# One jump moved to the end of TensorE's program, waits written in another order, banks claimed one at a time, and a redrawn list of steps

### What is the reference?

```python
# layer 0: 16 heads of 16, scale and shift from a condition
ada = silu(cond) @ Wada.T + bada                 # gamma1, gamma2, scale1, scale2, shift1, shift2
h = ln(x) * (scale1 + 1) + shift1
q, k, v = h @ Wqkv.T + bias                      # q and k normalised to length 1, q times a scale per head
x = x + (softmax(q k.T + attn_bias) v @ Wproj.T + bproj) * gamma1
x = x + (gelu((ln(x) * (scale2 + 1) + shift2) @ Wfc1.T + bfc1) @ Wfc2.T + bfc2) * gamma2
# layer 1: 4 heads of 64, rms norm scaled by the condition, q and k normalised, rotary positions, mask
q, k, v = (rms_norm(x) * (cond @ norm_w.T + 1)) @ qkv_w.T
x = x + softmax(mask(rope(q) rope(k).T)) v @ out_w.T
```

### Which lines change?

Four things change; the arithmetic stays.

1. `AFTER_SCORES` is gone. Both bodies now walk the list to its end, so that the jump over the bias body stands behind TensorE's last product.
2. In some places two or three waits of one step are written in another order.
3. `max_scores` claims its second bank just ahead of the first product that writes it, not ahead of the whole step. The tables `sums0` and `rsums1` wait once for their own two reductions, not after each.
4. The list is redrawn: the same 427 steps in another order. `busy` stays at 20 steps.

The core of the diff:

```diff
-busy:0 silu busy:1 const_sel busy:2 busy:3 busy:4 busy:5 const_v stats0:0 split_wqkv0:0 norm0:0 ada
+busy:0 busy:1 const_sel const_v busy:2 busy:3 silu busy:4 busy:5 busy:6 busy:7 busy:8 stats0:0 norm0:0
...
-AFTER_SCORES = max(i for i, step in enumerate(ORDER) if step[0] == "score0") + 1
...
             def qk_products(kind, b, i, key):
+                dst = claim(key)
                 pe.wait_ge(xm_ready, norm_no[(kind, b)] + 1)
-                dst = claim(key)
...
             def max_scores(b, p, with_bias):
 
-                if p == 0:
-                    for w in ("qT", "kT"):
-                        pe.wait_ge(*emptied((w, TB * b + 1, 1)))
-                dst = [claim(("mx", b, p, par)) for par in range(2)]
+                dst = []
                 for qc in range(TB):
                     for par in range(2):
+                        if qc == 0:
+                            dst.append(claim(("mx", b, p, par)))
+                        if p == 0 and (qc, par) == (0, 0):
+                            for w in ("kT", "qT"):
+                                pe.wait_ge(*emptied((w, TB * b + 1, 1)))
                         rows_ = head_rows(par)
...
             def project(key, n, w):
+                pe.wait_ge(at_ready, n + 1)
                 dst = claim(key)
-                pe.wait_ge(at_ready, n + 1)
...
             with nc.tensor.If(bias_flag == 0):
-                walk(ORDER[FIRST_SCORE:AFTER_SCORES], False)
+                walk(ORDER[FIRST_SCORE:], False)
             with nc.tensor.If(bias_flag != 0):
-                walk(ORDER[FIRST_SCORE:AFTER_SCORES], True)
-            walk(ORDER[AFTER_SCORES:], False)
+                walk(ORDER[FIRST_SCORE:], True)
...
             def row_max(b, p, par):
                 key = ("mx", b, p, par)
+                dve.wait_ge(*full(key))
                 if b >= 1 and (p, par) == (0, 0):
                     dve.wait_ge(shp_ready, b)
-                dve.wait_ge(*full(key))
...
                     for t in tiles:
                         dve.wait_ge(sq_ready, t + 1)
-                        step(v.tensor_reduce(ss[:, t % TB, :], qn[:, t % TB, :].rearrange("p (h d) -> p h d", d=D0),
-                                             AX.X, ALU.add))
+                        ins = v.tensor_reduce(ss[:, t % TB, :], qn[:, t % TB, :].rearrange("p (h d) -> p h d", d=D0),
+                                          AX.X, ALU.add)
+                    step(ins)
```

More of the change, by code:

```diff
@@ new lines @@
+square0:2.1 split_wproj gamma:2 gamma:3 max0:1.0 busy:19 score0:0.0 max0:1.1 score0:0.1 max0:1.2 score0:0.2
+root0:2 score0:0.3 max0:1.3 value0:0.0 max0:1.4 unit0:2.0 unit0:2.1 score0:0.4 score0:0.5 hi0:2.0 qk0:3.0
+qk0:3.1 max0:1.5 score0:0.6 take0:0.0 value0:0.1 max0:1.6 lo0:2.0 score0:0.7 hi0:2.1 v0:2 max0:1.7 value0:0.2
+turnq0:2.0 value0:0.3 neg0:1 take0:0.1 lo0:2.1 shift0:1 out0:0.0 turnq0:2.1 turnk0:2.0 turnk0:2.1 xbias0:0 mask
+sums0:3 out0:0.1 score0:1.0 score0:1.1 max0:2.0 max0:2.1 score0:1.2 score0:1.3 max0:2.2 value0:1.0 max0:2.3
```

102 lines of the change are left out of this document (50 added, 52 removed).

### What does the profiler show before the change?

How to read it: one execution, slowest core, us unless ns; L and a number is a source line. 1 busy time by engine, 2 the same in 40 slices (tenths; PEclk the granted TensorE clock), 3 DMA queues, 4 the chain that set the end, 5 groups by cost and what they waited for, 6 DMA issues and landing times.

```text
span 262.3 us, 5045 instructions
## 1 busy us (share of the span) xinstructions
PE 231.7 (88%) x1814; PEld 179.4 (68%) x1814; DVE 205.2 (78%) x422; ACT 144.0 (55%) x288; POOL 107.8 (41%) x183
## 2 busy tenths in 40 slices
PE   6599977988997898789599999999989599899992
PEld 2479555655665566457469999999977467677782
DVE  5578998888987988975652968787999887998742
ACT  2410561379678778767659839515634617373620
POOL 8366254252436006527236091176047471840000
PEclk9887997999999999999979999999999979999999
DMA  6860000006200000012001000000000000001012
GB/s 213 339 224 2 1 1 0 2 0 216 112 0 9 0 2 5 2 18 109 2 5 37 8 0 0 2 0 2 0 0 2 2 1 2 0 0 42 0 43 77
DMA packets 3641, 9.75 MB, mean 37 GB/s; under 512 B 536, under 2 KB 920, under 8 KB 3360
## 3 DMA queue, kind: packets, MB, share of 16 engines
q1 hardware_dynamic: 3616, 9.41, 10.0%
HBM read 8.23 MB, written 1.05 MB: 35 GB/s over the span
## 4 chain that ended last, share of the span: by engine, by line
PE 69%; DVE 12%; ACT 6%; issue 5%; DMA 4%; POOL 2%; SPq 1%; DVEq 0%; POOLq 0%; ACTq 0%
PE ring L771 11%; PE ring L773 10%; PE ring L772 10%; PE ring L777 8%; PE pv L878 6%; PE ring L832 5%; PE ring L1048 4%; DVE nm L1154 4%; PE pv L1063 3%; PE psx L908 3%; PE psx L858 3%; DMA stage_b<-in_wqkv 2%; PE psx L1038 2%; ACT qstk L650 2%; DMA qstk<-stage_a 2%
## 5 line engine op out<-in xcount | busy, mean ns | idle before, releaser
L1154 DVE TENSOR_REDUCE nm<-ring 128x2 f32<-128x512 f32 x64 | 41.2, 687 | 3.2 <-PE ring L832 1.9
L589 ACT ACTIVATE ps<-psx 128x1024 f32<-128x1024 f32 x32 | 31.0, 1024 | 8.7 <-PE psx L858 8.6
L771 PE MATMUL ring<-wqkv_hi,xm_hi 128*128 128x512 f32 (+1 forms) x64 | 24.1, 377 | 0.7 <-DVE stage_b L1403 0.5
L832 PE MATMUL ring<-kstk,qstk 64*128 64x256 f32 x128 | 16.0, 324 | 9.5 <-DVE nm L1154 7.7
L579 ACT ACTIVATE xmt<-ring,mod 128x256 f32<-128x256 f32 x16 | 8.2, 562 | 26.1 <-PE ring L777 26.1
L773 PE MATMUL ring<-wqkv_hi,xm_lo 128*128 128x512 f32 (+1 forms) x64 | 22.4, 350 | 0.0
L772 PE MATMUL ring<-wqkv_lo,xm_hi 128*128 128x512 f32 (+1 forms) x64 | 22.4, 350 | 0.0
L832 PEld LDWEIGHTS ring<-kstk,qstk 64*128 64x128 f32 x128 | 10.4, 188 | 17.4 <-DVE nm L1154 11.9
L435 POOL TENSOR_TENSOR rstd<-ve,half_neg 128x2 f32<-128x2 f32 x12 | 9.1, 758 | 29.9 <-DVE ve L1123 26.7
L771 PE MATMUL ring<-xm_hi,w_sb 128*128 128x256 f32 x64 | 18.6, 291 | 0.4 <-ACT ps L688 0.4
L479 POOL TENSOR_TENSOR qn<-qk 128x512 f32<-128x512 f32 x8 | 8.2, 1046 | 25.2 <-DVE qk L1259 12.8
(11 more groups left out here) (196 smaller groups left out, 682.6 us busy)
## 6 DMA issues: line engine op xcount, KB each, us to landing
stage_a<-in_wada SPq DMA_DIRECT2D x3, 512.0 KB, 8.5
xs<-in_x SPq DMA_DIRECT2D x4, 256.0 KB, 7.5
stage_a<-in_wfc SPq DMA_DIRECT2D x1, 1024.0 KB, 4.7
stage_b<-in_wfc SPq DMA_DIRECT2D x1, 1024.0 KB, 7.4
out<-x SPq DMA_DIRECT2D x4, 256.0 KB, 2.0
stage_b<-in_wqkv SPq DMA_DIRECT2D x1, 768.0 KB, 6.2
stage_a<-in_wqkv SPq DMA_DIRECT2D x1, 768.0 KB, 4.3
row<-in_rows SPq DMA_DIRECT2D x1, 394.0 KB, 7.8
```

The costliest lines, as they stand in the source:

```text
L589: a.activation(ps[:, n % 4], psx[:, n % 2], ACT.Exp).then_inc(exp_done, 1)
L771: mm(dst, lhs[0], rhs[0], start=start, stop=False)
L832: last = mm(dst[par][:, qc * L:(qc + 1) * L], qstk[rows_, b % 2, p, qc * P:(qc + 1) * P], kstk[rows_, b % 2, p, :], start=True, stop=not w ...
L1154: v.tensor_reduce(nm[:, :, par, p], bank(key).rearrange("p (q n) -> p q n", q=TB), AX.X, ALU.max, negate=True).then_inc(ring_dve, 1)
```

### What were the times without the change?

| | |
|---|---|
| time before, median of 3 runs | 264.31 us (261.11 to 264.39) |
| the profiled execution: its own time | 264.05 us |
| its span in the profile | 262.3 us |
| mean granted TensorE clock | 0.967 |
| busy: PE / PEld / DVE | 231.7 / 179.4 / 205.2 us |
| busy: ACT / POOL | 144.0 / 107.8 us |
| instructions | 5045 |

### What was predicted before the run?

TensorE was taken as the bound in the fc1 and fc2 products, coupled with VectorE in layer 0's row maxima and scores. 264.05 - (2.46 + 0.95 + 0.85 + 1.2 = 5.46) = 258.6 us; own range 257 to 260.3, 8 in 10 254.5 to 262.8.

### What happened to the run time?

Change in run time: -2.6%.

The changed kernel takes 256.44 us (median of 6 runs, 255.16 to 257.46) where the kernel before, in the same runs, takes 264.35. The ratio is 0.9737 with an interval from 0.9698 to 0.9775, so it is faster by 2.6%. A second measurement, beside the later experiments, gave 254.78 us and 0.9679 [0.9628, 0.9730]. Times here are medians of all runs, while ratios and intervals go by the runs in the fast state alone, so a ratio can differ from the quotient of two medians. The profiled execution took 257.46 us, with a span of 255.7 us, against 264.05 and 262.3 before: 6.6 us to explain.

A forecast was written before the change was run, and what follows sets the result against it.

The forecast's parts named there:

- start: Up to the first row maximum: VectorE's split0:0 can begin earlier, 0.85 us less, ends -1.1 and +1.1.
- layer 1: TensorE's 2.3 us wait for VectorE's rotated keys before turn1:1.1 stays or grows by a microsecond: 0, ends -1.5 and +1.5.
- jump's end: Behind TensorE's last products, VectorE's last addition and the output transfer cover the moved branch: cost 0, or 0.4 us late.
- The jump: Behind layer 0's last score products TensorE idles 2.70 us at the branch; without it work restarts 2.46 us earlier.
- The clock behind the gap: After TensorE's 2.70 idle us: 1.86 us of low clock saved, 0.9 returned waiting for the last exponential, net 0.95 less.
- The first batches: Stretch to 113.9 us, through layer 0's row maxima: new list and single claims together 1.2 us less, ends 0 and -4.6.
- only the jump counts: Rival: the table is neutral and the low clock falls somewhere else, leaving 2.46 us less: 261.6 us, chance 0.22.
- The table gives more: Rival: half of VectorE's 9.2 idle us in the score stretch return, rotated keys' wait shrinks 0.5: 254.7 us, chance 0.18.
- The split claims cost: Rival: in all 32 max0 steps a wait inside the product group costs a restart: 269.6 us or more, chance 0.07.
- the stall stays: Rival: code behind the first body stalls the same, or the end jump sticks out 0.4 us: 262.4 us, chance 0.05.

The follow-up runs named there:

- The swap undone: The changed kernel with v1:2 put back right behind v1:1 and normed2:3 behind turn1:1.1 in its list: 257.13 us, ratio 0.9760.

### Why was the prediction right, and where not?

All parts over the profiles, each difference between kernels that differ in little else:

| step | predicted us | measured us | from |
|---|---|---|---|
| jump and the clock behind it | -3.41 | -3.4 and -4.1 | jump alone (twice); jump put back |
| start | -0.85 | -0.46; -1.8 | before and after; mean of 8 profiles with the new start (37.6) less mean of 6 with the old (39.4) |
| single claims | inside -1.2, at most -1.8 | -2.2; about -4 | claims alone; list with claims together 78.1 and 79.2, single 74.5 in the mean |
| list, row maxima | inside -1.2 | about +2.5, with the low clock | single claims: old order 71.1 to 73.7 (mean 71.9 of 4), new 72.7 to 75.9 (74.5 of 4, fillers left out) |
| list, jump's part | not priced | -2.0, by moved work | 76.3 with the old list, 74.3 with the new, jump at the end in both |
| layer 1 | 0 | -1.75 | 65.87 and 64.12 |
| jump's end | 0 | 0; +0.65 in one profile | DRAIN at 254.4, end at 255.6; the list without waits and claims |

**The jump** was right in every step: the branch's length (3.33 to 3.84 us in thirteen traces), its place, the cover, and the work that starts in its place. In the fourteenth trace the branch took 4.81 us and came out from under the cover, by 0.65 us, where the prediction had allowed 0.4. Its price had to come from the trace: the figure of the Trainium skill's page "Advanced Engine Details and Errata", section "Control Flow Timing", would have made this term 0.1 us, and both runs of the jump alone go against that.

**The start** moved the way that was forecast. VectorE's first operation of `split0:0` begins at 11.99 us in the profile after, where it was 12.61. TensorE's 16 fillers took 3.62 us at full clock, less than either rate that I had allowed, so `qk0:0.0` starts at 13.23 and not at 15.02. The -1.8 of the means is larger, but the starts with the old list spread from 38.2 to 41.2 us.

**The clock behind the gap** was sized well for a reason that I chose rather than knew: 1.86 us saved, 0.9 lost to the next wait. In the changed kernel that wait is there almost to the number. The chain of waits, kernel after:

```profile
128.81 0.67 issue
129.47 1.02 ACT ps L588
...
130.54 1.07 PE pv L880 x16
```

The second group of sixteen products starts at 130.54, 0.80 us after the first one's end (129.74), since the last exponential ends just ahead of it. With the old list the wait was 0.21 us, because there `normed1:0` still stood between. What most likely brought the gain of the jump alone down to 3.4 us there is the other wait, of 0.97 us for VectorE at 132.90, which the kernel before doesn't have. So the agreement of 3.40 with 3.41 is luck in part: the lost microsecond was foreseen, but at another place.

**The first batches** is the step that failed, in its price and in its making. I put the single claims and the list into one number of -1.2 us. They are two effects of opposite sign, each larger than the sum. The claims were sized by their 14 waits at a quarter of a pair each, at most 1.8 us. The runs show 4.7 us less waiting of TensorE in the old list and 2.2 us of time. That each wait shortened by one product also lets the next group begin earlier would explain it, but no run separates that. The list lost because the clock fell: its part of the row maxima has a mean clock of 0.89 and not 0.98. The first stretch of low clock, from 40 to 50.2 us, follows the `max0` steps that lost their fillers, and it made VectorE wait 1.72 us at one place. The prediction named these fillers as a thing in favour of "only the jump counts" and gave them no price. The second, from 60.5 to 67.2 us, begins within the wait of 1.00 us for the transfer of `shift0:0`. The prediction named that wait too, as standing against the gain, but not the clock behind it. At equal clock the profiles show no loss by the order.

**Behind the scores**, the sum had only the jump, and the part became 2.0 us shorter than with the jump alone. TensorE's idle time isn't what shrank. The part `neg0:3` to `fc2:3`, kernel with the jump alone:

```profile
111.51:187.83 76.32, 74.07 (x646) 67.77 (x639) 57.73 (x122) 48.42 (x88) 33.18 (x36) 1.00 0.05 15
```

The same part, kernel after:

```profile
114.11:188.45 74.34, 71.81 (x636) 66.22 (x625) 58.30 (x121) 45.65 (x85) 34.39 (x35) 1.00 0.05 16
```

TensorE is idle 2.3 us in the one and 2.5 in the other; its work there fell by 2.3 us. The new list has `normed2:2` and `qk1:1.0` behind `fc2:3`, where they stood ahead, and `score0:2.6`, `score0:2.7` and `take0:2.0` ahead of the last `max0`. The two kernels with the old order up to there show the size of the second move: 75.14 and 75.18 us, 0.8 more than the new list. So the 2.0 us are work that went into the parts beside it, not a gain of `normed1:0` or `out0:3.0`.

**Layer 1** took in part of that work and still became shorter. Taken together, the two late parts are 142.2 us with the jump alone (second profile), 139.2 and 139.3 with the new order behind the last `max0`, and 138.5 in the changed kernel. The first step is the list's gain, 3 us; the second is the work of 0.8 us that went into the row maxima. With equal counts of TensorE's products (1068) the 3 us are 1.2 us less idle time and 1.8 us less busy time. The busy time fits the clock: all five profiles with the old order there have a stretch of more than 3 us at 0.50 in layer 1 (the 7 at 210 us in the clock row before is this), and none of the nine with the new order has one. The prediction took the wait for the rotated keys as "stays or grows by a microsecond". It fell from 2.3 to 0.77 us, and it had counted VectorE's work ahead of the keys and not TensorE's: `normed2:3` now fills that wait in part, and `v1:2` fills what follows. The swap undone costs 1.2 us, without a low clock. What removed the low clock I didn't separate. The exchanged waits are worth 0.3 us here, if anything (64.39 us without them), and 0.8 in the old list, each in a single profile.

**The rivals.** "Only the jump" (261.6 us) is what the jump alone gives, give or take two microseconds, and what the change without its claims and waits gives; the whole goes 5 to 7 us below it. "The table gives more" named the right time (254.7, measured 256.4 and 254.8) by a way that holds only in its smaller half: the wait for the rotated keys did shrink, but the row maxima did not lose half of VectorE's idle time, and the list's gain sits behind them. "The split claims cost" and "the stall stays" are refuted. The sign named for the former came, `max0` groups of 1.18 us where they took 0.5, but from the low clock: at full clock they still take 0.50.

The parts multiply as if they were independent: jump alone 0.9814 times waits and claims 0.9868 is 0.968, the changed kernel's 0.9679 or a little under its 0.9737. With the first measurement of the jump alone (0.9881) the product is 0.975. By this the list, over the whole kernel, is worth nothing that can be measured, in spite of the microseconds that it moves: what it gains behind the last row maximum it loses to the clock ahead of it.

### What carries over to other kernels?

A jump over a body that is not run belongs behind the last work of its engine. Its price is read from the branch's row, and what it gives when moved is the gap plus the slow clock behind it, less the waits that are late next. Ask also how much longer the branch may get before it comes out from under what covers it: here one of ten did. Where one step claims two buffers, claim each right ahead of the first instruction that writes it: here this gave 2 us in 264. Price a reordered list stretch by stretch, and for each stretch ask which engine is full there. Before a shorter stretch is called a gain, compare the engine's busy and idle time and its count of instructions in it: work may only have moved over the mark. And look at the granted clock of every stretch, for it can eat what the order gives.

### What did the runs show of the hardware?

The taken branch costs about the same wherever it stands. Behind the scores it took 3,527, 3,646, 3,658 and 3,826 ns; at the end, over a longer body, 3,326 to 3,842 ns in nine profiles and 4,813 in one. Why that one took longer is open.

In the changed kernel TensorE ran the first `max0` groups with no filler, and a wait for VectorE behind each, and its granted clock fell to 0.50, the 1.2 GHz level, at 40 us. It was still there at 50 us, though TensorE was busy in all of the last 5.00. With two filler products behind each group it stayed at 1.00. The same program came back to full clock at 50.2 us in one profile and at 46.7 in another, and only the first had a second stretch at 0.50, from 60.5 to 67.2 us. So where and how long the clock is low is not the kernel's alone. The row maxima of these two profiles differ by 3.15 us, and the clock is the one difference between them that I can name.
